# Routing scores by a sigmoid on ScalarE, low parts of the row sums later, and a second choice of groups moved back

## The chip, the cores and the metric

The kernel runs on one core of one Trainium2 chip. Its time is the device time in microseconds (us) of one launch. The kernel before took 767.77 us, the median of three runs (767.35 to 768.38).

A core has TensorE (matrix products), VectorE, ScalarE, GpSimd and a sync engine that issues the transfers. They run side by side and meet through semaphores. In the profile they are PE (and PEld for the loading of weights), DVE, ACT, POOL and SP.

## The reference, cut to what matters

The reference is one layer of a vision transformer over 32 images of 49 tokens: patch embedding, a linear-attention block with a decay, and a mixture of experts. The change sits in the last part. There `h` holds 1568 tokens of 256 channels, and 32 experts stand in 8 groups of 4:

```python
logits = h.astype(jnp.float32) @ gate_w.T
scores = jax.nn.sigmoid(logits)
sc = scores + gate_bias
grp = sc.reshape(-1, G, E // G)
group_scores = jax.lax.top_k(grp, 2)[0].sum(-1)      # best two of each group of 4
gidx = jax.lax.top_k(group_scores, TKG)[1]           # 4 of 8 groups
...
masked = jnp.where(smask > 0, sc, jnp.zeros_like(sc))
tki = jax.lax.top_k(masked, TOPK)[1]                 # 8 experts
tkw = jnp.take_along_axis(scores, tki, axis=1)
tkw = tkw / (tkw.sum(-1, keepdims=True) + 1e-20)
tkw = tkw * SCALE
...
g = jax.nn.silu(jnp.einsum('th,eih->tei', h, w_gate))
u = jnp.einsum('th,eih->tei', h, w_up)
routed = jnp.einsum('tei,ehi->th', g * u * combine[:, :, None], w_down)
```

Two shared experts are added to the routed ones for every token.

## The kernel before, in words

**Tiling.** The tokens are four blocks (`BLOCKS`) of 392 (`BT`), and a block is four groups of 98 tokens, two images each. Every product has 392 moving columns in a bank of PSUM. For precision each fp32 operand is split into a high part and a low part, and a product is three matmuls (lines 535 to 537, and 868 to 870 for the routed experts): low weights by high input, high by high, high by low.

**Stages, in the profile's time.** The patch embedding runs to about 59 us, attention to 292 us. Then comes the output projection of attention with the second normalization (`norm`), and between 341 and 372 us the two shared experts (`shared_up`, `shared_down`). From 373 us to the end the 32 routed experts follow in 16 pairs, in loops; a half pair works on two blocks with seven products for the two blocks' gates and ups, for which sums of weights and sums of inputs (the row sums) are needed.

**Routing.** It is done twice, each time for two blocks (round 0 for blocks 0 and 1, round 1 for blocks 2 and 3). TensorE makes the logits of a block (`route`, line 775), ScalarE takes exp(-x) (`route_exp`, line 1561), VectorE adds one and takes the reciprocal (lines 1200 and 1201). `route_groups` then adds the bias (1202), finds the sum of the best two of each group by maxima and minima (1206 to 1213), and picks four groups (1215 to 1223). `route_experts` picks eight experts and normalizes (1228 to 1239). TensorE transposes the result (`turn_comb`, line 784), ScalarE keeps it (`keep_comb`), and it goes to DRAM and back as broadcast rows (`store_comb`, `load_comb`), by which GpSimd weighs the gates of the routed experts (`weigh`, line 1869).

**What sets the order.** Nothing is scheduled by a program. Each engine runs its instructions in the order in which they are written and waits where a semaphore is awaited. On VectorE the stretch of interest is written as: `norm(2)`, round 0's `route_groups`, `norm(3)`, `shared_hidden(0)`, round 0's `route_experts`, `shared_hidden(1)`, `add_shared(0)`, `shared_hidden(2)`, `add_shared(1)`, round 1's `route_groups`, `shared_hidden(3)`, `add_shared(2)`, round 1's `route_experts`, and then the first routed pair. `norm(b)` adds the residual (line 1247), takes statistics (1252 to 1259), and scales to `x3_tok` (1264). `shared_hidden` (line 1282) multiplies gate and up, `add_shared` (line 1290) adds a finished down product to the token store.

**Who waits for VectorE.** TensorE's first products of a shared expert's second half need banks 2 and 3, which the last `norm` reads (`s_h2_done`). `turn_x3(3)` needs the last `x3_tok`. `turn_comb` needs `route_experts`. The first routed pair needs `shared_hidden(3)` and `add_shared(2)`, later in it two sums by VectorE (`second_ups`, line 1321) that stand behind round 1's `route_experts`.

**GpSimd** makes low parts. Around the change it runs `add_sums(0)` (the row sums of blocks 0 and 1, lines 1815 to 1820), `sums_low(0)` (their low parts, line 1825), `experts_input(2)` (the low part of block 2's input, line 1807), then for each shared block two low parts of the hidden values (line 1848), between them `experts_input(3)`, `add_sums(1)`, three low parts of weights (line 1841), and last `sums_low(1)`.

```python
for b in range(BLOCKS - 1):
    if b + 2 < BLOCKS:
        split_heads(b + 2, range(CH))
    if b == BLOCKS - 2:
        add_sums(0)
        sums_low(0)
    experts_input(b)
```

Of the kernel before, what the change touches and what calls it, by code (L numbers as in the profile page):

```python
# [26 lines left out]
ALU = mybir.AluOpType  # L27
ACT = mybir.ActivationFunctionType
# [18 lines left out]
GROUPS = 4  # L47
# [41 lines left out]
def build(nc, patches, w_tok, w_qkvg, w_o, w_ffn, params, w_route, b_route, ident_d, causal_d,  # L89
          comb_rows, out):  # L90
    with ExitStack() as ctx:
# [3 lines left out]
        def sem(name):  # L95
            return ctx.enter_context(nc.semaphore(name))
# [84 lines left out]
        comb = [w_edge[:, OPS_COLS + k * 2 * BT:OPS_COLS + (k + 1) * 2 * BT].bitcast(F32) for k in range(2)]  # L181


        x3_all = og[:, (CH - KD) * TOKENS:CH * TOKENS].rearrange("p (k t) -> p k t", k=KD)

        def x3_at(k, b):
            at = (CH - KD + k) * TOKENS + b * BT
            return og[:, at:at + BT]
# [30 lines left out]
        def xn_at(part, k, b):  # L219
            return xn[part][:, k * TOKENS + b * BT:k * TOKENS + (b + 1) * BT]  # L220
# [20 lines left out]
        def rview(at, n):  # L241
            return rt[0:GT, at:at + n]

        r_exp, r_score, r_choice, r_a, r_b, r_c, comb_tok = (rview(i * GE, GE) for i in range(7))
        r_max, r_min = rview(7 * GE, 2 * GG), rview(7 * GE + 2 * GG, 2 * GG)
        r_gs, r_t0, r_t1, r_gtop, r_top = (rview(7 * GE + (4 + i) * GG, GG) for i in range(5))
        r_sel = r_t1
# [74 lines left out]
        s_acc_set = sem("acc_set")  # L322
        s_h2_turned = sem("h2_turned")
        s_x3_done = sem("x3_done")
        s_exp_done = sem("exp_done")
        s_x3_turned = sem("x3_turned")
        s_x3_copied = sem("x3_copied")
        s_logits = sem("logits")
# [202 lines left out]
        def _(pe):  # L531
# [230 lines left out]
            def turn_x3(b):  # L762
                pe.wait_ge(s_x3_done, b + 1)
                if b == 0:
                    pe.wait_ge(s_masked, STEPS * CH)
                else:
                    pe.wait_ge(s_exp_done, b)
                turn_channels(x3_tok, 6, s_x3_turned)

            def route(b):  # L770
# [162 lines left out]
            shared_down(0)  # L933
            turn_comb(0)
            shared_up(2)
            pe.wait_ge(s_exp_done, BLOCKS)
            pe.wait_ge(s_comb_kept, 1)
            shared_down(1)
            shared_up(3)
# [15 lines left out]
        def _(dve):  # L955
# [220 lines left out]
            def r_op(ins):  # L1176
                rs[0] += 1
                ins.then_inc(s_r_step, 1)
                dve.wait_ge(s_r_step, rs[0])
# [10 lines left out]
                                            src[:, g * n:(g + 1) * n], LOW)  # L1190
                return ins

            def route_groups(i):

                score3 = r_score.rearrange("p (g e) -> p g e", e=EXPERTS)
                choice3 = r_choice.rearrange("p (g e) -> p g e", e=EXPERTS)
                dve.wait_ge(s_exp_done, 2 * (i + 1))
                if i >= 1:
                    dve.wait_ge(s_comb_done, i)
                r_op(dve.tensor_scalar(r_a, r_exp, 1.0, None, ALU.add))  # L1200
                r_op(dve.reciprocal(r_score, r_a))
                r_op(dve.tensor_tensor(choice3, score3, route_b[0:GT, :].rearrange("p (o e) -> p o e", o=1)
                                       .broadcast_to([GT, 2 * GROUPS, EXPERTS]), ALU.add))
                mx = r_max.rearrange("p (n a) -> p n a", a=2)
                mn = r_min.rearrange("p (n a) -> p n a", a=2)
                dve.tensor_tensor(mx, quad[:, :, 0:4:2], quad[:, :, 1:4:2], ALU.max)
                r_op(dve.tensor_tensor(mn, quad[:, :, 0:4:2], quad[:, :, 1:4:2], ALU.min))

                dve.tensor_tensor(r_gs, mx[:, :, 0], mx[:, :, 1], ALU.max)
                dve.tensor_tensor(r_t0, mx[:, :, 0], mx[:, :, 1], ALU.min)  # L1210
                r_op(dve.tensor_tensor(r_t1, mn[:, :, 0], mn[:, :, 1], ALU.max))
                r_op(dve.tensor_tensor(r_t0, r_t0, r_t1, ALU.max))
                r_op(dve.tensor_tensor(r_gs, r_gs, r_t0, ALU.add))
                for g in range(2 * GROUPS):
                    ins = dve.max(r_gtop[:, g * 8:(g + 1) * 8], r_gs[:, g * 8:(g + 1) * 8])
                r_op(ins)

                r_op(dve.memset(r_gtop.rearrange("p (n j) -> p n j", j=8)[:, :, TOP_GROUPS:8], HIGH))
                r_op(best_marked(r_sel, r_gtop, r_gs, ROUTE_GROUPS))
                r_op(dve.tensor_tensor(r_sel, r_sel, r_gs, ALU.not_equal))  # L1220
                r_op(dve.tensor_tensor(quad, quad, r_sel.rearrange("p (n o) -> p n o", o=1).broadcast_to(
                    [GT, GG, 4]), ALU.mult))
                r_op(dve.tensor_scalar(r_b, r_choice, 0.0, None, ALU.add))

            def route_experts(i):

                for g in range(2 * GROUPS):
                    ins = dve.max(r_top[:, g * 8:(g + 1) * 8], r_b[:, g * EXPERTS:(g + 1) * EXPERTS])
                r_op(ins)
                r_op(best_marked(r_c, r_top, r_b, EXPERTS))  # L1230
                r_op(dve.tensor_tensor(r_c, r_c, r_b, ALU.not_equal))
                r_op(dve.tensor_tensor(r_a, r_c, r_score, ALU.mult))
                r_op(dve.tensor_reduce(r_sum, r_a.rearrange("p (g e) -> p g e", e=EXPERTS), AX.X, ALU.add))
                r_op(dve.tensor_scalar(r_sum, r_sum, 1e-20, None, ALU.add))
                r_op(dve.reciprocal(r_inv, r_sum))
                if i >= 1:
                    dve.wait_ge(s_comb_turned, i)
                for g in range(2 * GROUPS):
                    ins = dve.tensor_scalar(comb_tok[:, g * EXPERTS:(g + 1) * EXPERTS],
                                            r_a[:, g * EXPERTS:(g + 1) * EXPERTS], r_inv[:, g:g + 1], ROUTE_SCALE,  # L1240
                                            ALU.mult, ALU.mult)
                ins.then_inc(s_comb_done, 1)
# [27 lines left out]
            for b in range(1, BLOCKS):  # L1270
                norm(b)
                if b == BLOCKS - 2:
                    route_groups(0)


            def shared_hidden(b):
                for e in range(2):
                    dve.wait_ge(s_u_ready, 2 * b + e + 1)
                    dve.wait_ge(s_silu_done, 2 * b + e + 1)
                    if b >= 1:  # L1280
                        dve.wait_ge(s_hid_lo, 2 * b - 1 + e)
                    dve.tensor_tensor(hidden[0][e], bank[2 * e + 1][:, 0:BT], silu_g[0][e],  # L1282
                                      ALU.mult).then_inc(s_hidden_done, 1)
# [11 lines left out]
            def add_shared(b):  # L1295
                add_down(b, b, first_bank=4 + 2 * (b % 2), again=False)
# [74 lines left out]
            dve.wait_ge(s_acc_set, 2 * BLOCKS)  # L1371
            add_shared(0)
            shared_hidden(2)
            add_shared(1)
            route_groups(1)
            shared_hidden(3)
            add_shared(2)
            route_experts(1)
            pair_units(1, 1, first=True)
            pair_units(2, 0)  # L1380
# [13 lines left out]
        def _(act):  # L1394
# [159 lines left out]
                    act.activation(sum_at(0, half, i), sum_raw[i],  # L1554
                                   ACT.Copy).then_inc(s_xsum_hi, 1)

            def route_exp(b):
                act.wait_ge(s_logits, b + 1)
                if b >= 2:
                    act.wait_ge(s_r_step, 1)  # L1560
                act.activation(r_exp.rearrange("p (g b e) -> p g b e", g=GROUPS, b=2)[:, :, b % 2, :],
                               bank[6][0:GT, 0:GROUPS * EXPERTS].rearrange("p (g e) -> p g e", g=GROUPS),
                               ACT.Exp, scale=-1.0).then_inc(s_exp_done, 1)

            split_heads(1, range(CH - 2))
            copy_y(0)
# [1 line left out]
            for b in range(BLOCKS - 1):  # L1568
                split_heads(b + 2, range(2))
                if b >= 1:  # L1570
                    route_exp(b - 1)
                split_heads(b + 2, range(2, 3))
                root_2(b)
                copy_h2(b)
                if b == BLOCKS - 2:
                    sums_high(0)
                split_heads(b + 2, range(3, CH - 2))
                copy_y(b + 1)
                split_heads(b + 2, range(CH - 2, CH))
                copy_x3(b)  # L1580
            route_exp(BLOCKS - 2)
            root_2(BLOCKS - 1)


# [80 lines left out]
            copy_x3(BLOCKS - 1)  # L1665
            split_ups(0, 0)
            shared_silu(1)
            route_exp(BLOCKS - 1)
            shared_high(1)
            keep_comb(0)  # L1670
            split_downs(0, 0)
# [20 lines left out]
        def _(pool):  # L1692
# [111 lines left out]
            def experts_input(b):  # L1804
                pool.wait_ge(s_x3_hi, 2 * (b + 1))
                pool.wait_ge(s_x3_copied, 2 * (b + 1))
                pool.tensor_tensor(xparts[1][:, :, b * BT:(b + 1) * BT], x3_all[:, :, b * BT:(b + 1) * BT],
                                   xparts[0][:, :, b * BT:(b + 1) * BT].bitcast(F32),
                                   ALU.subtract).then_inc(s_x3_lo, 1)


            def add_sums(half):
# [16 lines left out]
            for b in range(BLOCKS - 1):  # L1829
                if b + 2 < BLOCKS:  # L1830
                    split_heads(b + 2, range(CH))
                if b == BLOCKS - 2:
                    add_sums(0)
                    sums_low(0)
                experts_input(b)


            def split_low(slot, count, raw_slot, hi_count, done):
# [112 lines left out]
```

## Time and profile before

| | value |
|---|---|
| median of three runs | 767.77 us (767.35 to 768.38) |
| the profiled execution | 767.3 us, its span 765.5 us |
| PE busy | 733.8 us (96%), 5768 matmuls |
| DVE busy | 569.0 us (74%) |
| ACT busy | 364.2 us (48%) |
| POOL busy | 369.3 us (48%) |
| granted TensorE clock, mean | 0.991 of full speed |
| chain that ended last | PE 87%, DVE 9% |
| DMA | 94.39 MB, mean 123 GB/s |

The span is the stretch between the first and the last instruction that the profile shows; 1.8 us of the execution's time lie around it. Busy time is what an engine spends in instructions. A matmul is shown with its modelled end, so a row of them overlaps: what counts is the distance from start to start. The granted clock has two levels, 1.0 (2.4 GHz) and 0.5 (1.2 GHz).

### The profile page before, as it was taken

Reading aid. Unit: us, or ns where it says so; the run is one execution under the profiler, and the core shown is the slowest. Engines: PE = TensorE matmul, PEld = TensorE weight load, DVE = VectorE, ACT = ScalarE, POOL = GpSimd, SP = SyncE. Lnnn points to the kernel's source line nnn. Section 1 sums busy time; section 2 is a strip of 40 time slices with the busy share of each in tenths; the row PEclk is TensorE's granted clock in tenths of the full one; section 3 lists DMA queues with packets and bytes.
Section 4 is the critical chain, followed back from the end, with each engine's and each line's share of the span. In section 5 each row is a group of like instructions: output and inputs, shape, how many; then the busy total and the mean of one; then the engine's idle time right before and its main releaser. Section 6 shows DMA issues by size and latency. Waiting matters only on the chain.

```text
span 765.5 us, 17419 instructions
## 1 busy us (share of the span) xinstructions
PE 733.8 (96%) x5768; PEld 716.1 (94%) x5768; DVE 569.0 (74%) x1405; ACT 364.2 (48%) x769; POOL 369.3 (48%) x340
## 2 busy tenths in 40 slices
PE   6878999999999999998799999999999999999998
PEld 6778999999999998988799999999999999999997
DVE  5887878877777772488887768678777786787776
ACT  6455222222222224876356465565564655655643
POOL 5563899638538407773633433333334333333342
PEclk9989999999999999999999999999999999999999
DMA  7500655443142311000335345443344443454323
GB/s 266 175 1 8 214 194 197 160 165 137 65 155 94 117 41 42 1 1 7 98 105 198 106 140 181 159 159 112 121 169 159 159 132 107 162 165 162 130 64 105
DMA packets 43722, 94.39 MB, mean 123 GB/s; under 512 B 4640, under 2 KB 22176, under 8 KB 43680
## 3 DMA queue, kind: packets, MB, share of 16 engines
q1 hardware_dynamic: 43680, 93.85, 35.7%
q8 instruction: 24, 0.39, 0.2%
q14 instruction: 18, 0.15, 0.1%
HBM read 75.25 MB, written 18.58 MB: 123 GB/s over the span
## 4 chain that ended last, share of the span: by engine, by line
PE 87%; DVE 9%; issue 1%; ACT 1%; POOL 1%; DMA 1%; SPq 0%; DVEq 0%; ACTq 0%
PE bank L535 15%; PE bank L537 14%; PE bank L536 14%; PE bank L868 10%; PE bank L870 10%; PE bank L869 10%; PE bank L639 4%; PE bank L667 3%; PE bank L644 3%; PE bank L626 2%; DVE moving_parts L960 1%; DMA gated_heads<-in_w_tok 1%; PE bank L568 1%; PE bank L576 1%; DVE small L1052 1%
## 5 line engine op out<-in xcount | busy, mean ns | idle before, releaser
L1869 POOL TENSOR_TENSOR gated_heads<-gated_heads,weights_tok_out 128x392 f32<-128x392 f32 x128 | 129.6, 1034 | 244.0 <-ACT gated_heads L1654 200.1
L1290 DVE TENSOR_TENSOR token_store<-bank,token_store 128x392 f32<-128x392 f32 x136 | 70.2, 557 | 82.1 <-PE bank L537 82.1
L1654 ACT ACTIVATE gated_heads<-bank 128x392 f32<-128x392 f32 x128 | 61.0, 511 | 104.4 <-PE bank L870 103.6
L535 PE MATMUL bank<-moving_parts,weights_tok_out 128*128 128x392 f32 x240 | 84.8, 353 | 9.6 <-DVE moving_parts L960 6.9
L1473 ACT ACTIVATE work<-bank,small 128x392 f32<-128x392 f32 x32 | 18.9, 589 | 123.6 <-DVE gated_heads L1143 123.6
L535 PE MATMUL bank<-xn_hi,weights_even 128*128 128x392 f32 x160 | 59.3, 371 | 4.7 <-DVE work L1247 2.8
L535 PEld LDWEIGHTS bank<-moving_parts,weights_tok_out 128*128 128x128 f32 x240 | 46.0, 191 | 11.2 <-issue 7.1
L536 PE MATMUL bank<-xn_hi,weights_even 128*128 128x392 f32 x160 | 56.0, 350 | 0.0
L537 PE MATMUL bank<-xn_lo,weights_even 128*128 128x392 f32 x160 | 55.7, 348 | 0.0
L1622 ACT ACTIVATE bank<-bank 128x392 f32<-128x392 f32 x64 | 29.6, 481 | 41.9 <-PE bank L870 41.6
L537 PE MATMUL bank<-moving_parts,weights_even 128*128 128x392 f32 x144 | 49.2, 341 | 0.0
L536 PE MATMUL bank<-moving_parts,weights_even 128*128 128x392 f32 x144 | 48.9, 340 | 0.0
L535 PE MATMUL bank<-xn_hi,weights_odd 128*128 128x392 f32 x128 | 46.7, 365 | 0.0
L1115 DVE SCALAR_TENSOR_TENSOR work<-bank,channel_params,powers_q 64x392 f32<-64x392 f32 x64 | 40.0, 625 | 8.8 <-PE bank L537 8.3
L535 PE MATMUL bank<-moving_parts 128*128 128x392 f32 x128 | 43.8, 342 | 1.5 <-issue 1.5
L537 PE MATMUL bank<-moving_parts,weights_odd 128*128 128x392 f32 x128 | 43.7, 341 | 0.0
L1124 DVE SCALAR_TENSOR_TENSOR work<-bank,channel_params,powers_q 64x64 f32<-64x64 f32 (+1 forms) x192 | 43.6, 283 | 0.0
L536 PE MATMUL bank<-xn_hi,weights_odd 128*128 128x392 f32 x128 | 43.6, 340 | 0.0
L536 PE MATMUL bank<-moving_parts,weights_odd 128*128 128x392 f32 x128 | 43.5, 340 | 0.0
L537 PE MATMUL bank<-xn_lo,weights_odd 128*128 128x392 f32 x128 | 43.4, 339 | 0.0
L1594 ACT ACTIVATE moving_parts<-gated_heads 128x392 fp32r<-128x392 f32 x72 | 34.2, 524 | 13.5 <-DVE gated_heads L1282 9.2
L1308 DVE TENSOR_TENSOR gated_heads<-gated_heads 128x392 f32<-128x392 f32 x64 | 38.5, 640 | 2.1 <-POOL gated_heads L1869 2.1
(228 smaller groups left out, 2352.2 us busy)
## 6 DMA issues: line engine op xcount, KB each, us to landing
weights_tok_out<-comb_dram SPq DMA_DIRECT2D x128, 196.0 KB, 3.5
weights_raw<-in_w_ffn SPq DMA_DIRECT2D x17, 768.0 KB, 6.0
weights_raw<-in_w_qkvg SPq DMA_DIRECT2D x8, 512.0 KB, 4.8
sum_in_even<-in_w_ffn SPq DMA_DIRECT2D x8, 512.0 KB, 4.3
weights_raw<-in_w_ffn SPq DMA_DIRECT2D x8, 512.0 KB, 4.1
operand_sums<-sum_in_even SPq DMA_DIRECT2D x8, 512.0 KB, 2.7
operand_sums<-sum_out_even SPq DMA_DIRECT2D x8, 512.0 KB, 2.7
operand_sums<-weights_raw SPq DMA_DIRECT2D x8, 512.0 KB, 4.2
```

The source lines that it names most:

```text
L535: pe.matmul(dst, wl, xh, start=first, stop=False)
L536: pe.matmul(dst, wh, xh, start=False, stop=False)
L537: mm = pe.matmul(dst, wh, xl, start=False, stop=last)
L868: pe.matmul(dst[:, 0:BT], wl, x[0], start=start, stop=True, skip_group_check=True)
L869: pe.matmul(dst[:, 0:BT], wh, x[0], start=False, stop=True, skip_group_check=True)
L870: return pe.matmul(dst[:, 0:BT], wh, x[1], start=False, stop=True, skip_group_check=True)
L1115: dve.scalar_tensor_tensor(out=q_dec[rows, h, 0:BT].rearrange("p (g t) -> p g t", g=GROUPS), in0=src, scalar=q_bias, in1=tab_q[rows, bass. ...
L1124: ins = dve.scalar_tensor_tensor(out=near_queries(rows, h, j), in0=src[:, :, q0:q0 + NEAR_Q[j]], scalar=q_bias, in1=table.rearrange("p (o ...
L1290: ins = dve.tensor_tensor(acc(b, m), bank[first_bank + m][:, 0:BT], acc(b, m), ALU.add)
L1308: dve.tensor_tensor(hidden[1][e], up_second[e], weighted[1][e], ALU.mult).then_inc(s_hidden_done, 1)
L1654: act.activation(silu_g[t][e], bank[e if t == 0 else 2 + e][:, 0:BT], ACT.Silu).then_inc(s_silu_done, 1)
L1869: pool.tensor_tensor(weighted[t][e], silu_g[t][e], comb[t][:, e * BT:(e + 1) * BT], ALU.mult).then_inc(s_weighted_done, 1)
```

## The change: what it does

Four edits, all in the mixture of experts. ScalarE computes the sigmoid of the logits itself, into one of two buffers, one for each round; VectorE's sum and reciprocal are gone, and so is ScalarE's wait for them before block 2. VectorE's `route_groups` is cut in two, `group_scores` (bias and best two of each group) and `best_groups` (the four groups). In round 0 they stand where `route_groups` stood. In round 1 `group_scores` stands ahead of `add_shared(1)`, and `best_groups` behind `add_shared(2)`. On GpSimd `sums_low(0)` is issued after `experts_input(2)`, and each `experts_input` is two instructions of 392 columns where it was one of 784. TensorE and the sync engine keep their order; they wait on `s_scored`, which is `s_exp_done` renamed.

```diff
-        r_exp, r_score, r_choice, r_a, r_b, r_c, comb_tok = (rview(i * GE, GE) for i in range(7))
+        r_even, r_odd, r_choice, r_a, r_b, r_c, comb_tok = (rview(i * GE, GE) for i in range(7))
+        r_scores = [r_even, r_odd]
...
-            def route_groups(i):
-
-                score3 = r_score.rearrange("p (g e) -> p g e", e=EXPERTS)
+            def group_scores(i):
+
+                score3 = r_scores[i].rearrange("p (g e) -> p g e", e=EXPERTS)
                 choice3 = r_choice.rearrange("p (g e) -> p g e", e=EXPERTS)
-                dve.wait_ge(s_exp_done, 2 * (i + 1))
+                dve.wait_ge(s_scored, 2 * (i + 1))
                 if i >= 1:
                     dve.wait_ge(s_comb_done, i)
-                r_op(dve.tensor_scalar(r_a, r_exp, 1.0, None, ALU.add))
-                r_op(dve.reciprocal(r_score, r_a))
                 r_op(dve.tensor_tensor(choice3, score3, route_b[0:GT, :].rearrange("p (o e) -> p o e", o=1)
...
                 r_op(dve.tensor_tensor(r_gs, r_gs, r_t0, ALU.add))
+
+            def best_groups(i):
+
                 for g in range(2 * GROUPS):
                     ins = dve.max(r_gtop[:, g * 8:(g + 1) * 8], r_gs[:, g * 8:(g + 1) * 8])
...
-                r_op(dve.tensor_tensor(r_a, r_c, r_score, ALU.mult))
+                r_op(dve.tensor_tensor(r_a, r_c, r_scores[i], ALU.mult))
...
                 if b == BLOCKS - 2:
-                    route_groups(0)
+                    group_scores(0)
+                    best_groups(0)
...
             add_shared(0)
             shared_hidden(2)
+            group_scores(1)
             add_shared(1)
-            route_groups(1)
             shared_hidden(3)
             add_shared(2)
+            best_groups(1)
             route_experts(1)
...
-            def route_exp(b):
+            def score_experts(b):
                 act.wait_ge(s_logits, b + 1)
-                if b >= 2:
-                    act.wait_ge(s_r_step, 1)
-                act.activation(r_exp.rearrange("p (g b e) -> p g b e", g=GROUPS, b=2)[:, :, b % 2, :],
+                act.activation(r_scores[b // 2].rearrange("p (g b e) -> p g b e", g=GROUPS, b=2)[:, :, b % 2, :],
                                bank[6][0:GT, 0:GROUPS * EXPERTS].rearrange("p (g e) -> p g e", g=GROUPS),
-                               ACT.Exp, scale=-1.0).then_inc(s_exp_done, 1)
+                               ACT.Sigmoid).then_inc(s_scored, 1)
...
-                pool.tensor_tensor(xparts[1][:, :, b * BT:(b + 1) * BT], x3_all[:, :, b * BT:(b + 1) * BT],
-                                   xparts[0][:, :, b * BT:(b + 1) * BT].bitcast(F32),
-                                   ALU.subtract).then_inc(s_x3_lo, 1)
+                for m in range(KD):
+                    ins = pool.tensor_tensor(xn_at(1, m, b), x3_at(m, b), xn_at(0, m, b).bitcast(F32), ALU.subtract)
+                ins.then_inc(s_x3_lo, 1)
...
                 if b == BLOCKS - 2:
                     add_sums(0)
-                    sums_low(0)
                 experts_input(b)
+            sums_low(0)
```

VectorE's instructions from the end of `norm(2)` to the start of `norm(3)`, before. `router` holds the routing tiles, `work` the tokens in work, `bank` is PSUM.

```order
L1264 TENSOR_SCALAR work<-work,small 98x256 x4
L1200 TENSOR_SCALAR router<-router 98x256
L1201 RECIPROCAL router<-router 98x256
L1202 TENSOR_TENSOR router<-router,route_b 98x256
L1206 TENSOR_TENSOR router<-router 98x128
L1207 TENSOR_TENSOR router<-router 98x128
```

And now, line numbers being those of the changed file:

```order
L1264 TENSOR_SCALAR work<-work,small 98x256 x4
L1199 TENSOR_TENSOR router<-router,route_b 98x256
L1203 TENSOR_TENSOR router<-router 98x128
L1204 TENSOR_TENSOR router<-router 98x128
L1206 TENSOR_TENSOR router<-router 98x64
```

Two instructions are gone there, and the same two in round 1. The other place on VectorE is round 1, from `shared_hidden(2)` to the start of `route_experts`, before:

```order
L1282 TENSOR_TENSOR gated_heads<-bank,gated_heads 128x392 x2
L1290 TENSOR_TENSOR token_store<-bank,token_store 128x392 x2
L1200 TENSOR_SCALAR router<-router 98x256
L1201 RECIPROCAL router<-router 98x256
L1202 TENSOR_TENSOR router<-router,route_b 98x256
...
L1223 TENSOR_SCALAR router<-router 98x256
L1282 TENSOR_TENSOR gated_heads<-bank,gated_heads 128x392 x2
L1290 TENSOR_TENSOR token_store<-bank,token_store 128x392 x2
L1228 MAX router<-router 98x8 x8
```

And now (`gated_heads` holds the hidden values, `token_store` the sums by token):

```order
L1283 TENSOR_TENSOR gated_heads<-bank,gated_heads 128x392 x2
L1199 TENSOR_TENSOR router<-router,route_b 98x256
...
L1210 TENSOR_TENSOR router<-router 98x64
L1291 TENSOR_TENSOR token_store<-bank,token_store 128x392 x2
L1283 TENSOR_TENSOR gated_heads<-bank,gated_heads 128x392 x2
L1291 TENSOR_TENSOR token_store<-bank,token_store 128x392 x2
L1215 MAX router<-router 98x8 x8
...
L1223 TENSOR_SCALAR router<-router 98x256
L1228 MAX router<-router 98x8 x8
```

The eight instructions of `group_scores` come before the sum of block 1, and the choice of groups (1215 to 1223) after the sum of block 2. On GpSimd, behind `add_sums(0)`, before:

```order
L1820 TENSOR_TENSOR work<-gated_heads,powers_q 128x392
L1825 TENSOR_TENSOR row_sums_first<-powers_q,row_sums_first 128x392 x3
L1825 TENSOR_TENSOR row_sums_first<-work,row_sums_first 128x392
L1807 TENSOR_TENSOR xn_lo<-gated_heads,xn_hi 128x2x392
L1848 TENSOR_TENSOR moving_parts<-gated_heads,moving_parts 128x392 x2
```

And now:

```order
L1820 TENSOR_TENSOR work<-gated_heads,powers_q 128x392
L1808 TENSOR_TENSOR xn_lo<-gated_heads,xn_hi 128x392 x2
L1825 TENSOR_TENSOR row_sums_first<-powers_q,row_sums_first 128x392 x3
L1825 TENSOR_TENSOR row_sums_first<-work,row_sums_first 128x392
L1848 TENSOR_TENSOR moving_parts<-gated_heads,moving_parts 128x392 x2
```

The low parts of the row sums have changed places with the low part of block 2's input, which waits for ScalarE's copy of that block. ScalarE's instructions, its table loads among them, stand in the same order as before, with a sigmoid where each exponential stood.

## Rows read from the trace of the kernel before

**Rows 1.** Busy time by engine in four stretches: columns PE, PEld, DVE, ACT, POOL, PEclk, DMA.

```profile
341.00:352.00 11.00, 8.16 (x48) 7.74 (x47) 9.99 (x53) 4.82 (x10) 0.64 (x1) 0.84 0.01 2
...
360.20:371.70 11.50, 11.50 (x66) 11.50 (x66) 7.03 (x10) 7.26 (x14) 11.42 (x11) 1.00 0.57 157
...
372.85:388.10 15.25, 10.74 (x50) 9.79 (x49) 14.69 (x75) 5.22 (x12) 8.41 (x8) 0.89 0.01 2
...
423.50:447.00 23.50, 23.50 (x134) 23.50 (x132) 17.50 (x36) 13.50 (x31) 8.10 (x8) 1.00 0.44 148
```

**Rows 2.** Instructions of TensorE in order of time, first stop: start, length, name, [idle before].

```profile
346.45 0.44 PE L535 MATMUL bank<-xn_hi,weights_even 128*128 128x392 f32 x1 [2.84 <-DVE work L1247]
...
349.83 1.94 PE L576 MATMUL bank<-identity,work 98*128 98x98 f32 x16
...
351.56 0.42 PE L535 MATMUL bank<-xn_hi,weights_even 128*128 128x392 f32 x1
```

**Rows 3.** The same view of VectorE around the first routing round.

```profile
332.23 2.55 DVE L1264 TENSOR_SCALAR work<-work,small 98x256 f32<-98x256 f32 x4
...
334.70 0.28 DVE L1200 TENSOR_SCALAR router<-router 98x256 f32<-98x256 f32 x1
...
336.80 0.42 DVE L1202 TENSOR_TENSOR router<-router,route_b 98x256 f32<-98x256 f32 x1
...
337.26 0.99 DVE L1206 TENSOR_TENSOR router<-router 98x128 f32<-98x128 f32 x1
...
338.17 1.10 DVE L1207 TENSOR_TENSOR router<-router 98x128 f32<-98x128 f32 x1
...
339.84 1.87 DVE L1212 TENSOR_TENSOR router<-router 98x64 f32<-98x64 f32 x1
...
345.11 1.29 DVE L1247 TENSOR_TENSOR work<-bank,token_store 98x512 f32<-98x512 f32 x2
...
348.94 1.38 DVE L1264 TENSOR_SCALAR work<-work,small 98x256 f32<-98x256 f32 x4
```

**Rows 4.** The same view of GpSimd at that place.

```profile
334.46 3.64 POOL L1825 TENSOR_TENSOR row_sums_first<-powers_q,row_sums_first 128x392 fp32r<-128x392 f32 x3 [0.48 <-ACT row_sums_first L1554]
...
339.80 1.84 POOL L1807 TENSOR_TENSOR xn_lo<-gated_heads,xn_hi 128x784 fp32r<-128x784 f32 x1 [0.67 <-ACT xn_hi L1549]
```

**Rows 5.** Groups of ScalarE by line: the table load ahead of the routing exponential.

```profile
L1561 ACT ACT_TABLE_LOAD x4 | 5.1, 1283 | 0.1
```

**Rows 6.** The view of rows 2 for TensorE: second stop, and the one behind it.

```profile
373.72 0.41 PE L868 MATMUL bank<-xn_hi,moving_parts 128*128 128x392 f32 x1 [0.87 <-issue]
...
376.89 0.44 PE L868 MATMUL bank<-xn_hi,moving_parts 128*128 128x392 f32 x1 [2.40 <-DVE gated_heads L1282]
...
378.31 0.69 PE L868 MATMUL bank<-row_sums_first,moving_parts 128*128 128x392 f32 x1 [0.62 <-DVE token_store L1290]
...
388.10 0.46 PE L868 MATMUL bank<-xn_hi,moving_parts 128*128 128x392 f32 x1 [0.62 <-DVE gated_heads L1321]
...
407.97 0.42 PE L535 MATMUL bank<-moving_parts 128*128 128x392 f32 x1 [1.54 <-issue]
```

**Rows 7.** The same view of VectorE around the second routing round.

```profile
357.80 1.26 DVE L1239 TENSOR_SCALAR router<-router 98x32 f32<-98x32 f32 x8
...
364.31 0.57 DVE L1282 TENSOR_TENSOR gated_heads<-bank,gated_heads 128x392 f32<-128x392 f32 x1 [0.37 <-PE bank L537]
...
371.81 0.28 DVE L1207 TENSOR_TENSOR router<-router 98x128 f32<-98x128 f32 x1
...
373.18 0.64 DVE L1215 MAX8 router<-router 98x8 f32<-98x8 f32 x8
...
376.27 1.04 DVE L1282 TENSOR_TENSOR gated_heads<-bank,gated_heads 128x392 f32<-128x392 f32 x2
...
378.17 0.84 DVE L1228 MAX8 router<-router 98x8 f32<-98x32 f32 x8
...
383.24 3.39 DVE L1239 TENSOR_SCALAR router<-router 98x32 f32<-98x32 f32 x8
```

More of the change, by code:

```diff
@@ L181, in build @@
         comb = [w_edge[:, OPS_COLS + k * 2 * BT:OPS_COLS + (k + 1) * 2 * BT].bitcast(F32) for k in range(2)]
-        x3_all = og[:, (CH - KD) * TOKENS:CH * TOKENS].rearrange("p (k t) -> p k t", k=KD)
         def x3_at(k, b):
@@ L324, in build @@
         s_x3_done = sem("x3_done")
-        s_exp_done = sem("exp_done")
+        s_scored = sem("scored")
         s_x3_turned = sem("x3_turned")
@@ L766, in turn_x3 @@
                 else:
-                    pe.wait_ge(s_exp_done, b)
+                    pe.wait_ge(s_scored, b)
                 turn_channels(x3_tok, 6, s_x3_turned)
@@ L935, in _ @@
             shared_up(2)
-            pe.wait_ge(s_exp_done, BLOCKS)
+            pe.wait_ge(s_scored, BLOCKS)
             pe.wait_ge(s_comb_kept, 1)
@@ L1570, in _ @@
                 if b >= 1:
-                    route_exp(b - 1)
+                    score_experts(b - 1)
                 split_heads(b + 2, range(2, 3))
@@ L1580, in _ @@
                 copy_x3(b)
-            route_exp(BLOCKS - 2)
+            score_experts(BLOCKS - 2)
             root_2(BLOCKS - 1)
@@ L1667, in _ @@
             shared_silu(1)
-            route_exp(BLOCKS - 1)
+            score_experts(BLOCKS - 1)
             shared_high(1)
```

## The prediction

> **What bounds the kernel now.** I read the table of busy time by stretch first. In the loops of routed pairs TensorE is busy 23.5 of 23.5 us at full clock, 132 weight loads, 0.178 us from matmul to matmul [rows 1]. Nothing in the change touches those loops, so it can pay only between 334 and 410 us, where the table shows two weak stretches, at a granted clock of 0.84 and 0.89 of full speed. I then read TensorE's instructions there for their stops, and VectorE's and GpSimd's for what they did meanwhile.
>
> First stop: TensorE stands 2.84 us, until 346.45, for the first instruction of `norm(3)` on VectorE (L1247) [rows 2]. That stands behind `route_groups`, begun at 334.70 and over at 345.11 [rows 3]. After the stop TensorE runs part of its next work at half clock, 16 transposes in 1.94 us, and starts `shared_up(1)` at 351.56 [rows 2].
>
> Second stop: from 372.85 to 388.10, 15.25 us, TensorE is busy 10.74 us [rows 1]. It waits 0.87 us for what the profile can't name (the sums of weights come by DMA at that time), 2.40 us for `shared_hidden(3)` and 0.62 us for `add_shared(2)`; at 388.10 it has waited again, 0.62 us, for the two sums (L1321) [rows 6]. VectorE is busy 14.69 of the same 15.25 us [rows 1]: it is the bound there. Between the stops TensorE is never idle (11.50 of 11.50 us) [rows 1].
>
> **Part 1: sigmoid for exponential, sum and reciprocal.** On VectorE L1200 starts at 334.70 and L1202 at 336.80 [rows 3]: 2.10 us go, twice. On ScalarE one activation replaces another of the same size, and its table load stays where it was, 1.28 us each [rows 5]; I cost it at nothing, and the load stands ahead of the wait for the logits, so TensorE's work hides it. If sigmoid itself were slower, even by its whole load time, only round 1's last block would come near a reader. ScalarE's dropped wait for block 2 was long fulfilled (nothing).
>
> **Part 2: low parts of the row sums later.** GpSimd runs them from 334.46, then block 2's low part from 339.80 to 341.64 [rows 4]. In just that time VectorE's small instructions stretch: L1206 to 0.99 and L1207 to 1.10 us [rows 3], where L1207 takes 0.28 alone [rows 7], and L1212, half as wide, to 1.87 us, ending when GpSimd's 1.84 us instruction does [rows 3, 4]. So 0.71 + 0.82 + 1.6 = 3.1 us of `route_groups` are waits for GpSimd. Now GpSimd is idle from 334 to 339.8, so round 0's choice runs in clear: it ends 2.1 + 3.1 = 5.2 us earlier, at 339.9. The same four low parts (3.64 us for three, 4.9 for four at that rate [rows 4]) move to 341.8 to 346.5, into `norm(3)`. Their price is a wait of its scaling (L1264): 1.38 us alone, 2.55 with GpSimd at work [rows 3]. That is 1.2 us for one or two GpSimd instructions in the way; here two or three are, and a small L1259 too. I take 2.1 us, between 1.2 and 3.4. Nobody needs these low parts before the first routed pair. The cut of `experts_input` in two costs GpSimd some 0.2 us that nobody awaits.
>
> The Trainium skill ("SBUF — State Buffer", "Who interferes with whom") says that a VectorE instruction with two SBUF inputs and a GpSimd instruction that reads SBUF exclude each other, the loser waiting in full. By that rule the trace agrees: 1.87 us against 0.28.
>
> **The first stop, new.** `x3_tok` was ready at 350.32 (348.94 + 1.38) [rows 3]; now at 350.32 - 5.2 + 2.1 = 347.2, and `turn_x3` of about 0.8 us (16 transposes in 1.94 at half clock, so 8 in about half that, less at full clock [rows 2]) ends at 348.0. TensorE itself, with no stop from 346.45 - 2.84 = 343.6 and at full clock, would need 12 x 0.178 = 2.1 us and the transposes, 1.0 to 1.7: 346.8 to 347.4. VectorE is later, so `shared_up(1)` starts at 348.0 instead of 351.56: 3.5 us gained, 2.3 with the high price of part 2, 4.4 if the price is nearly nothing. What is late next is `turn_x3` behind `norm(3)`, under 1 us.
>
> From there to 372.85 TensorE has no hole to lose the gain in, unless it finds a new one: `turn_comb(0)` needs round 0's `route_experts`, which moves by more than TensorE does (it follows `shared_hidden(0)`, right behind `norm(3)`), and the DMAs behind `keep_comb(0)` move with it. So 372.85 becomes 369.3.
>
> **Part 3: the second choice in two pieces.** `group_scores(1)` starts behind `shared_hidden(2)` (364.31 + 0.57 [rows 7]), now about 361.3. Alone it is some 2.0 us (L1202 0.42, seven more at 0.28 or less [rows 3, 7]). But GpSimd is busy 11.42 of 11.5 us there [rows 1], and all eight instructions have two SBUF inputs. Waits are 0 to 6.3 us (GpSimd's six or seven instructions until it is through); I take 4.5, as L1206, L1207 and L1212 waited 0.7 to 1.6 each. Then `add_shared(1)` and `shared_hidden(3)`, 2.0 us, and VectorE is free at 369.9, 0.6 after TensorE's `shared_down(2)`. The waits of TensorE for `shared_hidden(3)` (2.40) and most of the 0.87 that a DMA sets stay or go with little effect, since VectorE's own chain is longer: `add_shared(2)` 1.0, `best_groups(1)` 3.1 (373.18 to 376.27), and what ran from 378.17 to 388.10, 9.9 us (`route_experts(1)`, `add_down(3)`, the two sums) [rows 6, 7]. That is 0.6 + 1.0 + 3.1 + 9.9 = 14.6 us after `shared_down(2)`, against 15.25: 0.6 us more gained. Bounds: L1239 took 3.39 us under GpSimd and 1.26 nearly alone [rows 7], so waits inside may be 2.1 less and the lateness 0.6 less (gain 3.3); or `best_groups(1)`, until now in clear, waits 2.1 more at its three last instructions and the lateness is 2.4 (loss 3.3). With the whole choice behind it, `route_experts(1)` is what is late next.
>
> **The clock.** TensorE now reaches the product of 388.10 early and stands 4 to 6 us for VectorE. Before, after stops of 2.84 us and of 3.9 us in pieces, it ran part of each stretch at half clock (0.84 and 0.89 in the mean [rows 1]). Half clock before 388 cost nothing, as VectorE was the bound; behind it, it costs six products 1.07 us more ahead of `turn_comb(1)`. I take 1.0, from 0 to 1.6. What comes after is spared: TensorE has another stop of 1.54 us at 407.97 [rows 6], set by the path of the weights of round 1 through DRAM, so it is `turn_comb(1)` that counts.
>
> **Sum.** 3.5 + 0.6 - 1.0 = 3.1 us. The profiled execution took 767.3, so 764.2; the median of the runs shown is 0.5 higher, which gives 764.7, and I say 764.5.
>
> **The rivals.**
>
> *More is won (gain about 6.3).* GpSimd's work is hidden beside VectorE's own: waits in `norm(3)` are small (4.0 from the first stop), L1239 is back at 1.26, VectorE isn't late: 4.0 + 3.3 - 1.0 = 6.3, so 761.2. For it: L1202 kept its 0.42 in GpSimd's busy time [rows 3]. Against: 11.42 of 11.5 us.
>
> *The second stop gives the first back (gain 0 to 1.5).* Gain 2.3, no 0.6, clock 1.6: 0.7, so 766.8. For it: VectorE's 14.69 of 15.25 us [rows 1], to which the change adds work behind `shared_down(2)`. Against: 2.1 us of round 1 are deleted outright.
>
> *Slower: the lock.* Each of the eight instructions of `group_scores(1)` waits for one GpSimd instruction (6.3 us), the three of `best_groups(1)` 2.1, and what waited in `route_experts(1)` still waits. Then 3.5 - 3.3 - 1.0 = -0.8, so 768.4; with the high price in `norm(3)` as well 769.6. It decides from 3.1 us of waits beyond those I took. For it: three of the eight did so in round 0. Against: GpSimd has as many instructions as before, so waits in one place are missing in another. By the rule that the Trainium skill states ("SBUF — State Buffer", "Who interferes with whom"), all eight would wait; it is this case.
>
> *Nothing, as the sigmoid brings other table loads.* The order shows none more or less.
>
> **How the numbers follow.** Forecast (gain 1.6 to 5) 0.53; more 0.22; given back 0.14; slower 0.11. This kernel's runs tell a change of over 0.2%, 1.5 us. Faster: 0.53 + 0.22 and a little of the third, 0.77. Same: 0.13. Slower: 0.10. The range goes from 761.3 (nearly all of the second case) to 766.9 (most of the third), and leaves out the slower case and the far ends.
>
> **What would show it.** No stop of over 1 us before `norm(3)`, and full clock from 343 to 352; `shared_up(1)` at 347 to 349.5; the choice of round 0 over by 340; `shared_down(2)` over at 369 to 370.5; a stop of 4 to 6 us before the product of L868 that was at 388.10, starting now near 384; from 410 on every row earlier by one amount. Wrong would be: `x3_tok` later than 349, `shared_hidden(3)` later than 373, or a new stop at `turn_comb(0)` or at a DMA.

## The result and the profile after

The changed kernel takes 761.57 us in the median of four runs (760.76 to 762.12), the kernel before 767.94 us in four. The ratio is 0.9918 (95% interval 0.9906 to 0.9931), some 6.4 us less. I forecast 764.5 us in a range from 761.3 to 766.9: faster was right, and the time lies in the range, 0.3 us from its lower end, but the gain was twice my 3.1 us. As a number it is that of my rival "more is won" (761.2), which I gave 0.22.

The table of busy time by stretch, kernel after, same columns as [rows 1] (the last number is GB/s); the stretches are those of the two stops and a turn of the loop, where they lie now:

```profile
341.00:352.00 11.00, 10.72 (x73) 10.50 (x73) 10.45 (x45) 9.47 (x20) 9.02 (x10) 1.00 0.01 2
...
369.00:385.00 16.00, 11.56 (x61) 10.99 (x61) 15.28 (x78) 6.98 (x16) 9.39 (x10) 0.94 0.01 2
417.00:440.50 23.50, 23.50 (x134) 23.50 (x133) 17.49 (x36) 13.49 (x31) 8.05 (x8) 1.00 0.44 149
```

The loop is the same 23.5 us. In the first stretch TensorE is busy 10.72 of 11 us at full clock, where it was 8.16 at 0.84. TensorE's instructions in order of time, kernel after, answering to [rows 2, 6]:

```profile
347.04 0.89 PE L575 MATMUL bank<-identity,work 98*128 98x98 f32 x8 [0.28 <-DVE work L1264]
347.71 0.42 PE L534 MATMUL bank<-xn_hi,weights_even 128*128 128x392 f32 x1
...
369.42 0.41 PE L867 MATMUL bank<-xn_hi,moving_parts 128*128 128x392 f32 x1 [0.40 <-issue]
...
382.30 0.45 PE L867 MATMUL bank<-xn_hi,moving_parts 128*128 128x392 f32 x1 [4.04 <-DVE gated_heads L1322]
...
402.13 0.41 PE L534 MATMUL bank<-moving_parts 128*128 128x392 f32 x1 [0.50 <-issue]
```

The first stop is gone but for 0.28 us (`turn_x3` behind `norm(3)`); `shared_up(1)` starts at 347.71 instead of 351.56. The second is now one stop of 4.04 us, for the two sums by VectorE, with 0.40 us ahead of the pair. This profile starts the last part of the kernel 0.33 us later than that of before (logits of block 2 at 340.19 and 339.86). The lag is there already at the end of attention (the same activation of ScalarE starts at 291.06 and 290.72), ahead of everything that was changed, so it has nothing to do with the change. So from here on I measure from the start of block 2's logits to the end of the span: 425.64 us before, 419.51 after, 6.13 less.

VectorE in the two routing rounds, kernel after, answering to [rows 3, 7]:

```profile
335.22 0.41 DVE L1199 TENSOR_TENSOR router<-router,route_b 98x256 f32<-98x256 f32 x1
335.66 0.29 DVE L1203 TENSOR_TENSOR router<-router 98x128 f32<-98x128 f32 x1
...
340.34 1.29 DVE L1247 TENSOR_TENSOR work<-bank,token_store 98x512 f32<-98x512 f32 x2
...
344.67 2.31 DVE L1264 TENSOR_SCALAR work<-work,small 98x256 f32<-98x256 f32 x4
...
360.96 0.71 DVE L1199 TENSOR_TENSOR router<-router,route_b 98x256 f32<-98x256 f32 x1
...
365.62 1.33 DVE L1208 TENSOR_TENSOR router<-router 98x64 f32<-98x64 f32 x1
366.99 0.22 DVE L1209 TENSOR_TENSOR router<-router 98x64 f32<-98x64 f32 x1
...
370.35 0.63 DVE L1215 MAX8 router<-router 98x8 f32<-98x8 f32 x8
...
375.07 0.85 DVE L1228 MAX8 router<-router 98x8 f32<-98x32 f32 x8
...
379.57 1.26 DVE L1239 TENSOR_SCALAR router<-router 98x32 f32<-98x32 f32 x8
```

Round 0's choice is 5.1 us, from 335.22 to 340.34, where it was 10.4. Its first eight steps take 2.0 us. In round 1 the same eight take 6.5 us (360.96 to 367.5): L1208 needs 1.33 us, and its neighbour of the same size 0.22, as soon as GpSimd is through (at 366.87). Six of the eight are long, the two behind 366.87 are not. GpSimd, kernel after:

```profile
364.33 2.54 POOL L1841 TENSOR_TENSOR moving_parts<-weights_raw,weights_odd 128x512 fp32r<-128x512 f32 x2
...
375.88 2.02 POOL L1869 TENSOR_TENSOR gated_heads<-gated_heads,weights_tok_out 128x392 f32<-128x392 f32 x2
383.79 2.00 POOL L1869 TENSOR_TENSOR gated_heads<-gated_heads,weights_tok_out 128x392 f32<-128x392 f32 x2 [5.89 <-ACT gated_heads L1654]
```

### The profile page after: what moved, and what is told of

Same layout as the page of the kernel before. It is cut to its first block, busy times and chain, and to the rows that moved or that the text cites. A ratio compares the mean times of both kernels' runs of the same rounds, so it can differ in the third digit from the quotient of the medians.

```text
span 759.7 us, 17417 instructions
## 1 busy us (share of the span) xinstructions
PE 732.2 (96%) x5768; PEld 714.9 (94%) x5768; DVE 558.4 (74%) x1401; ACT 363.8 (48%) x769; POOL 368.6 (49%) x344
## 4 chain that ended last, share of the span: by engine, by line
PE 87%; DVE 9%; issue 1%; ACT 1%; POOL 1%; DMA 1%; SPq 0%; DVEq 0%; ACTq 0%
PE bank L534 15%; PE bank L536 14%; PE bank L535 14%; PE bank L867 10%; PE bank L869 10%; PE bank L868 10%; PE bank L638 4%; PE bank L666 3%; PE bank L643 3%; PE bank L625 2%; DVE moving_parts L959 1%; DMA gated_heads<-in_w_tok 1%; PE bank L567 1%; DVE small L1051 1%; DVE work L1264 1%
## 5 line engine op out<-in xcount | busy, mean ns | idle before, releaser
L1314 DVE TENSOR_TENSOR moving_parts<-bank,moving_parts 128x392 fp32r<-128x392 f32 x64 | 33.2, 560 | 8.4 <-ACT moving_parts L1594 8.3
```

## The experiments

Ratios are to the kernel before on the same chip, with intervals; its medians on the three chips of the experiments are in the first row, that beside "after" is 767.94. "From the logits" is the stretch defined above, from one profile each, as a difference to before. It is no finer than half a microsecond: the same kernel profiled twice gave -6.13 and -5.87 (after, e9), and -7.30 and -7.81 (e7, e10).

| kernel | median us | ratio (95%) | from the logits |
|---|---|---|---|
| before | 767.2 to 767.4 | 1 | 425.64 |
| after | 761.57 | 0.9918 (0.9906 to 0.9931) | -6.13 |
| e1 only sigmoid | 764.53 | 0.9965 (0.9953 to 0.9978) | -3.07 |
| e2 only GpSimd's move | 766.34 | 0.9990 (0.9982 to 0.9999) | -1.14 |
| e12 only the division | 766.83 | 0.9991 (0.9981 to 1.0002) | -0.02 |
| e3 after, undivided | 762.40 | 0.9939 (0.9926 to 0.9952) | -5.36 |
| e4 after, move undone | 764.17 | 0.9963 (0.9949 to 0.9978) | -3.82 |
| e5 after, inputs in one piece | 762.68 | 0.9933 (0.9919 to 0.9946) | -4.65 |
| e6 scores earlier | 761.77 | 0.9921 (0.9908 to 0.9935) | -6.80 |
| e7 scores and choice earlier | 760.29 | 0.9895 (0.9879 to 0.9910) | -7.30 |
| e8 second row sums late | 766.86 | 0.9991 (0.9980 to 1.0002) | -1.35 |
| e9 after, once more | 761.88 | 0.9919 (0.9905 to 0.9933) | -5.87 |
| e10 as e7, once more | 759.74 | 0.9896 (0.9881 to 0.9912) | -7.81 |
| e11 as e7, weights late | 761.20 | 0.9914 (0.9901 to 0.9928) | -6.06 |

**Each part alone.** e1 leaves the sigmoid. e2 and e12 are the kernel before with one edit each:

```diff
 # e2
                     add_sums(0)
-                    sums_low(0)
                 experts_input(b)
+            sums_low(0)
 # e12
             shared_hidden(2)
+            route_groups(1)      # up to the group scores
             add_shared(1)
-            route_groups(1)
             shared_hidden(3)
             add_shared(2)
+            best_groups(1)
```

> Of the change only the sigmoid is left: round 1 undivided behind add_shared(1), GpSimd's low parts and one-piece inputs as before. Theory A (VectorE's chain is the bound in both stops; a gain is deleted work plus deleted waits for GpSimd): 2.1 us off in each round, waits of about 3 us in round 0 stay; the first stop shrinks from 2.8 to under 1 us, half clock there is gone, shared_up(1) starts 2 to 3 us earlier, the product behind the second stop 4 to 5 us earlier: 763.0 to 764.0 us. Theory B (most of the 6.4 us comes from the deleted waits and the new order): gain of 2.1 us at most, 765.8 or more.

> Kernel before, with only GpSimd's low parts of the first row sums moved behind block 2's input. Theory A: L1206, L1207 and L1212 of round 0 fall back to 0.2 to 0.3 us each (3.1 us less), L1264 of norm(3) rises from 1.4 to about 2.3; the first stop is almost gone, and with it half clock; 2 to 3 us faster, 764.9 to 765.9. Rival (the waits only move, into norm(3) and round 1): within 0.5 us of before.

> Kernel before, with only the division of round 1: scores, sum and reciprocal among them, ahead of add_shared(1), the choice of groups behind add_shared(2). Theory A: the first stop stays 2.8 us; VectorE's 1.6 us idle ahead of add_shared(1) is filled, more waits for GpSimd take some of it back: 0 to 1.5 us faster than before, 765.7 to 767.2. Rival (division alone is worth the 1.6 to 2 us by which after beats no_split): 765.0 to 765.6.

Measured: e1 is 2.7 us faster by its ratio (1.7 to 3.6), 3.07 in its trace: a little short of what I expected. The interval does not exclude the 2.1 of theory B, only the trace lies past it. Round 0's waits stayed (3.1 us over its first four steps), the first stop is 0.66 us, and the product behind the second stop comes 3.05 us earlier, not 4 to 5. e2 gave 0.8 us (0.1 to 1.4) of the 2 to 3 expected, a miss, with 1.71 us left of the first stop.

In e2's profile the early steps are indeed short, but the late ones are long (VectorE, kernel e2, and GpSimd beside it):

```profile
339.31 0.22 DVE L1212 TENSOR_TENSOR router<-router 98x64 f32<-98x64 f32 x1
...
341.88 0.78 DVE L1220 TENSOR_TENSOR router<-router 98x64 f32<-98x64 f32 x1
342.69 1.16 DVE L1221 TENSOR_TENSOR router<-router 98x256 f32<-98x256 f32 x1
343.89 1.00 DVE L1223 TENSOR_SCALAR router<-router 98x256 f32<-98x256 f32 x1
```

```profile
340.74 1.84 POOL L1807 TENSOR_TENSOR xn_lo<-gated_heads,xn_hi 128x784 fp32r<-128x784 f32 x1 [5.77 <-ACT xn_hi L1549]
342.54 3.22 POOL L1825 TENSOR_TENSOR row_sums_first<-powers_q,row_sums_first 128x392 fp32r<-128x392 f32 x3
```

With sum and reciprocal still in it, the choice isn't over when GpSimd starts at 340.74, and three steps wait some 2 us.

e12's gain is not told from nothing (-0.2 to 1.5 us by its interval, 0.02 in the trace). But the clock hides something there: the product behind the sums came 0.9 us earlier than before, measured from the logits, and then TensorE ran at half clock from its first product on, so that `turn_comb(1)` followed 2.13 us behind it instead of 1.18.

The three alone add up to 4.23 us in the traces, together they give 6.13. Of the 1.9 us between, 1.2 are the move, worth 1.1 us alone and 2.3 beside the sigmoid (below): the sigmoid makes the choice short enough for the gap that the move opens. The rest, 0.8 us, is the division's, and e12's clock accounts for it.

**Each part taken back.**

```diff
 # e3: kernel after
             shared_hidden(2)
-            group_scores(1)
             add_shared(1)
+            group_scores(1)
+            best_groups(1)
             shared_hidden(3)
             add_shared(2)
-            best_groups(1)
 # e4: kernel after
                     add_sums(0)
+                    sums_low(0)
                 experts_input(b)
-            sums_low(0)
 # e5: kernel after, experts_input
-                for m in range(KD):
-                    ins = pool.tensor_tensor(xn_at(1, m, b), x3_at(m, b), ...)
+                pool.tensor_tensor(xparts[1][:, :, b * BT:(b + 1) * BT], ...)
```

> Kernel after, with round 1 undivided at its old place behind add_shared(1). Theory A: VectorE stands idle again for about 2.4 us ahead of add_shared(1) but waits less for GpSimd in the scores, and shared_hidden(3) keeps TensorE 2 us longer, which VectorE's chain hides: 0 to 1 us slower than after, 761.6 to 762.6. Rival (the division is worth what my prediction missed, 2 to 3 us): 763.5 to 764.5.

> Kernel after, with the low parts of the first row sums at their old place. Theory A: round 0 gets waits of 2 to 3 us back, norm(3) loses 0.9; shared_up(1) starts 1 to 2.5 us later, and the end with it: 762.6 to 764.0. Rival (the waits would be hidden by the time TensorE is busy anyway): within 0.5 us of after, 761.6.

> Kernel after, with each experts_input as one GpSimd instruction of 784 columns again. Theory A: GpSimd isn't waited for; a wait of VectorE for it lasts up to 1.8 us instead of 1.0, so norm(3) or route_experts(0) may lose 0 to 0.8 us, most of it hidden: 761.4 to 762.2. Rival (the cut is a part of the gain): 1 us or more slower than after.

Measured: e3 is where theory A has it, e4 0.2 us past its upper end; both rivals fall. Beside the sigmoid, the move is worth 2.3 us in the traces (e4: -3.82 against -6.13; e1 to e3: -3.07 against -5.36) and the division 0.8 us. By the ratios it is 3.5 and 1.6 us, and the intervals of e3 and after touch, so the division's worth is the less certain. In e4 the first stop is back with 0.81 us and `norm(3)` starts at 343.80. e5 is inconclusive: its interval overlaps that of after. Its trace is 1.5 us longer. Its product behind the sums stands at 382.30 as in after, and its logits at 339.91, so 0.3 us come ahead of that product; 0.7 us are the half clock in the six products behind it, below, and the last 0.5 follow `turn_comb(1)`.

**Where GpSimd goes, the waits go.** e8 moves `add_sums(1)` on GpSimd from block 1 to behind the last shared block, `sums_low(1)` behind the first `weigh`, and the copies on ScalarE behind the first half pair.

```diff
                 if b == 1:
-                    add_sums(1)
                     split_low(G0, 1, 0, 1, s_wsplit_lo)
...
                 if b == 3:
-                    sums_low(1)
+                    add_sums(1)
```

> Kernel after, with GpSimd's add_sums(1) (four instructions of about 1.03 us) moved from the time of group_scores(1) to behind the last shared block, and their copies on ScalarE behind the first half pair. Theory A: the waits of group_scores(1) (4.5 us in after) follow GpSimd's instructions and fall to 2 to 3 us; the waits in best_groups(1) and route_experts(1) rise; the end within 1 us of after. Rival (the eight instructions are slow for another reason, such as ScalarE or DMA traffic): group_scores(1) still takes 6.5 us.

Measured: `group_scores(1)` takes 5.2 us (361.22 to 366.45), not 6.5, so waits of 3.2 us are left of 4.5. I expected a little less, but the rival falls, by these rows above all (VectorE, and GpSimd beside it):

```profile
364.47 1.20 DVE L1206 TENSOR_TENSOR router<-router 98x64 f32<-98x64 f32 x1
365.59 0.21 DVE L1207 TENSOR_TENSOR router<-router 98x64 f32<-98x64 f32 x1
```

```profile
362.95 2.64 POOL L1841 TENSOR_TENSOR moving_parts<-weights_raw,weights_odd 128x512 fp32r<-128x512 f32 x2
```

GpSimd is through at 365.59, 1.3 us earlier than in after, and now the last four steps are short (0.21 to 0.23 us) and not the last two. The waits in `best_groups(1)` rose by 0.2 us, those in `route_experts(1)` fell. The end is a miss, 5 us slower than after: I had put ScalarE's copies behind work that waits for TensorE, which waits for VectorE. GpSimd's low parts of the second row sums, which need these copies, end at 389.39, and TensorE stands 5.16 us until 389.49.

**VectorE's chain is the bound.** In after, VectorE is idle 2.14 and 0.85 us around `shared_hidden(2)`. e6 puts `group_scores(1)` there, e7 `best_groups(1)` ahead of `shared_hidden(3)` as well, and e11 takes e7 and puts the last four steps of `route_experts(1)` behind `second_ups`.

```diff
 # e7 (e6 leaves best_groups(1) where it is)
             add_shared(0)
+            group_scores(1)
             shared_hidden(2)
-            group_scores(1)
             add_shared(1)
+            best_groups(1)
             shared_hidden(3)
             add_shared(2)
-            best_groups(1)
```

> Kernel after, with group_scores(1) moved one place further forward, ahead of shared_hidden(2), into 2.1 and 0.85 us in which VectorE stands idle in the trace of after. Theory A (VectorE's chain from there to the 4.04 us stop of TensorE is the bound): up to 3 us of idle time filled, the stop shrinks to 1.5 to 3 us; gain 1 to 2.5 us, 759.0 to 760.6. Rival (late shared_hidden(2) delays ScalarE's and GpSimd's parts of it, and TensorE gets a stop at shared_up(3) or shared_down(2)): 761.5 to 763.

> As scores_early, and best_groups(1) ahead of shared_hidden(3) instead of behind add_shared(2). Theory A: VectorE fills its idle time up to shared_hidden(3), which is ready for TensorE at about 369.5; the stop of 4.04 us falls to under 1 us and half clock at 383 with it: gain 2 to 4 us, 757.5 to 759.5. Rival (TensorE waits for shared_hidden(3) and add_shared(2) instead, as it did before the change): gain under 1 us.

> The changed kernel once more, on the same chip as the three beside it: 761.0 to 762.1 us, ratio to before 0.991 to 0.993. In its profile the stop of TensorE before the last sums of the first half pair is 4.0 us, and half clock begins within 1.3 us of its end, early or late, so turn_comb(1) comes 1.2 to 2.2 us behind that product.

> group_scores(1) ahead of shared_hidden(2) and best_groups(1) ahead of shared_hidden(3), once more beside after. Theory A: the stop of TensorE of 4.0 us is 2.1 us and half clock is absent: 1 to 2.5 us faster than after on the same chip, 759.3 to 760.6. Rival (the difference between the two calls was the chip's): within 0.5 us of after.

> As both_early, and round 1's last four steps of route_experts (sum, guard, reciprocal, scaling) behind the two sums that TensorE waits for. Theory A: TensorE's product behind the sums comes up to 2 us earlier, but turn_comb(1) then waits for the scaling; what counts is turn_comb(1), which moves by 0 to 1.3 us: 758.5 to 760.3, against 760.3 for both_early. Rival (the path through DRAM behind comb_done(2) sets the end, and it becomes later): 760.5 to 762.

Measured: e6 is a miss: it isn't told from after by its time, which lies in the rival's range, and its stop is still 3.82 us. The idle time that it filled came back: VectorE waits 1.78 us ahead of `shared_hidden(3)` and 1.51 us ahead of `add_shared(2)`, and that is where e7 has its `best_groups(1)`. The stop of TensorE that the rival named isn't there.

e9 is as expected: a stop of 4.08 us, `turn_comb(1)` 1.42 us behind the product. e7 falls short of its 757.5 to 759.5, but e7, and e10 beside e9 on one chip, are faster than after: 759.74 (758.82 to 759.92) against 761.88 us (760.92 to 762.48), 2.1 us. TensorE, kernel e10:

```profile
370.23 0.45 PE L867 MATMUL bank<-row_sums_first,moving_parts 128*128 128x392 f32 x1 [0.61 <-DVE token_store L1291]
...
380.08 0.45 PE L867 MATMUL bank<-xn_hi,moving_parts 128*128 128x392 f32 x1 [2.06 <-DVE gated_heads L1322]
```

The stop of 4.04 us has become 0.61 and 2.06 us. It is not shorter still because `route_experts(1)` now runs wholly beside GpSimd: L1239 takes 3.44 us again. I expected no half clock in e10, but it is there, though not in e7. e10's trace is the shorter one all the same, as its broadcast rows landed sooner (GpSimd's second wait for them is 1.70 us, in e7 2.75). e10 beats both kernels. e11 is a miss, at 761.2 in the range of its rival. TensorE's product behind the sums came 2.2 us earlier than in e7, but `turn_comb(1)` then waited:

```profile
382.50 0.69 PE L783 MATMUL bank<-identity,router 98*64 98x98 f32 x4 [2.77 <-DVE router L1242]
```

and VectorE's next sums started at 382.27, measured from the logits 1.2 us later than in e10: the stop had only changed places. The rest of the way, from `turn_comb(1)` to the stop at the path through DRAM, was 19.4 us, against 18.4 to 18.9 in all other kernels that have that stop. So the rival's path became longer too, by what is open.

## Why the prediction came out as it did

*The bound, the places, the mechanism: right.* Both stops, what each waited for, the waits beside GpSimd, and what would be late next (`turn_x3`, then the sums behind `route_experts(1)`) are in the profile after. "Choice of round 0 over by 340" was 340.3, `shared_down(2)` over at 369.0. e1, e2, e4 and e8 tie them to their causes. The sizes were off, all three to one side: the forecast's 3.5 + 0.6 - 1.0 = 3.1 became 4.2 + 2.0 - 0.2 = 6.0. That the range held it is owed to the rival "more is won", from which its lower end was taken, and that this rival met the number is in part luck: its sum was 4.0 + 3.3 - 1.0, so it had the second stop 1.3 us too good and the clock 0.8 us too dear.

*Part 2 and the first stop.* I took 2.1 us for GpSimd's work in `norm(3)`. L1264 took 2.31 us instead of 1.38 and L1259 0.66 instead of 0.17, 1.4 us. `shared_up(1)` gained 3.85 us, 4.2 without the later start. In after, the four low parts were done at 346.2, before the last of L1264.

*Part 3.* The waits of `group_scores(1)` were the 4.5 us that I took, and VectorE was 0.4 us late where I had 0.6. The mis-sized term is what follows. I kept `route_experts(1)` at its old length, waits and all, and `best_groups(1)` at its own: 3.1 + 8.4 = 11.5 us. They took 4.7 + 5.7 = 10.4. The waits moved into the choice (1.6 us) and out of the experts, because GpSimd runs out of work: its last instruction of that stretch ends at 377.90, and it stands 5.89 us until TensorE and ScalarE give it gates. I had named this ("GpSimd has as many instructions as before, so waits in one place are missing in another") and put it into the rivals and the bounds, not into the sum. So the second stop gave 36.54 - 34.59 = 1.95 us and not 0.6.

*The clock.* It fell, but later than I placed it. The granted clock of TensorE by stretch, kernel after, columns PE busy, PEclk, DMA:

```profile
382.00:383.00 1.00, 0.70 (x4) 1.00 0.00 0
383.00:384.00 1.00, 1.00 (x6) 0.60 0.00 0
```

Four of six products ran at full clock, and `turn_comb(1)` came 1.40 us behind the first of them, against 1.18 before: 0.2 us, not 1.0. The rest of the half clock, to 386.6, fell where TensorE has slack: the stop at the path through DRAM went from 1.54 to 0.50 us. In e5 the same stop (4.05 us) was followed by half clock at once, `turn_comb(1)` came 2.13 us behind, and the end was later: there the term has its forecast size. The same stretch, kernel e5:

```profile
382.00:383.00 1.00, 0.70 (x2) 0.63 0.00 0
```

It depends on where the fall happens to lie, and no run here shows what places it: behind the stop of 2.06 us in e10 the clock fell within 1 us, behind that of 2.09 us in e7 it stayed full.

*The rivals.* "Slower: the lock" had the right mechanism in `group_scores(1)`, where waits took 4.5 us, and some of it in `best_groups(1)` (1.6 of 2.1 us). It fails in `route_experts(1)`, where it kept the old 3.1 us and 0.4 were left: 6.5 us of waits over round 1, where it had 11.5 and my sum 7.6. Before, they were 4.7. "The second stop gives the first back" fails on the 1.95 us. The sigmoid changed no table load.

## What to carry to other kernels

Before you price a chain of small VectorE instructions, look at what GpSimd does in the same microseconds: here eight of them cost 2.0 us of work and 4.5 us of waits. Lay the chain beside the other engine's instructions over its whole length, and don't keep the waits of one place when you add them in another. Their sum isn't fixed either: with the same GpSimd instructions round 1 had 4.7 us of waits before, 5.6 in e3, 6.5 in after and 8.6 in e10 (lengths of the three parts less what they take in clear), and the fastest kernel has the most; its chain starts earlier. What counts is when the chain ends. Two edits that meet (a shorter chain, a wider gap) can be worth more together than apart: the move gave 1.1 us alone and 2.3 beside the sigmoid, so try them together before discarding the one that gives little.

## What the runs showed of the hardware

- A VectorE step with two inputs in SBUF mostly waits for the GpSimd instruction under way: in after, L1207 and L1208 (98x64) took 0.22 us alone and 1.33 us beside it. Not every step waits: L1202 kept its 0.42 us beside GpSimd in the kernel before [rows 3, 4]. A small tensor_scalar waited too (98x4: 0.17 to 0.66 us). The eight-fold maxima and replacements never did, with GpSimd at work or not (0.63 and 0.64 us for L1215). The Trainium skill ("SBUF — State Buffer", "Who interferes with whom") says that a VectorE instruction with two SBUF inputs and a GpSimd instruction that reads SBUF contend for a lock, and that the one that comes second waits. The runs agree, e8 above all.
- One table load on ScalarE took 1.28 us, and the activation behind it started at once (load at 344.44, activation at 345.73 in after). The Trainium skill ("ScalarE: Activation LUTs", "What ACT_TABLE_LOAD costs") has 2.66 us for a switch, a drain among it. No drain is seen here, and the measurement decides.
- After a stop of 4 us TensorE kept its full clock for about 1 us in after and lost it at once in e5, with the same work ahead of it. I did not expect this spread, and no run here says what sets it.
